# A fused scan-and-experts kernel: decay factors in PSUM, all output adds on VectorE, routing one-hots on ScalarE

## The chip, the cores and the metric
The kernel runs on one core of a Trainium2 chip. The metric is device time in microseconds (us) of one execution. Before the change three runs gave 1816.24, 1816.93 and 1818.41; their median is 1816.93 us.

The core's engines are TensorE (PE for matmuls, PEld for its weight loads), VectorE (DVE), ScalarE (ACT) and GpSimd (POOL); SyncE (SP) issues most DMAs. SBUF is the on-chip memory of 128 partitions, PSUM the accumulator memory of eight banks, each 512 fp32 wide.

## What is computed
x has 8 batches of T = 1024 tokens with D = 256 channels. Two residual blocks, cut to what matters here:

```
# block 1, on layernorm(x): a recurrence over t with N = 8 states per channel
dt = soft_clamp(softplus(x @ W_dt.T + b_dt), .001, .1, .5); Bp = x @ W_B.T; Cp = x @ W_C.T
dA = exp(soft_clamp(dt * A, -8, 8, .5))            # tanh, then exp
h  = h * dA + (dt * x) * Bp                        # for each of N states
if t % 10 == 0: h = h * min(20 / (norm(h) + 1e-8), 1)
y  = sum over n of h[n] * Cp[n] + D_param * x
# block 2, on layernorm(x): 15 experts, top 3 per token, and a shared expert
scores = softmax(xt @ gate_w.T); topk_w, topk_idx = top_k(scores, 3)
a = gelu(g) * xh * mult; yexp = a @ fc2.T + b2     # [xh, g] = xt @ fc1.T + b1, per expert
hs = xt @ s_fc1_w.T + s_fc1_b                      # shared expert, FS = 512
ys = (gelu(hs[FS:]) * hs[:FS] * s_mult) @ s_fc2_w.T + s_fc2_b
```

## The kernel before
All is fp32. Four stages follow each other: the projections of block 1 (0 to 155 us of the profile), the scan (155 to 819), routing and the second half of the shared expert (819 to 1162), the experts (from 1162). The change touches the second and the third. Each engine has its own list of instructions, written out by hand in Python loops; semaphores order them across engines. Nothing is scheduled automatically.

**Scan stage.** The work is cut into 64 units j = (batch b, state n). A unit has the 256 channels as two halves of 128 partitions (k = 0, 1) and 1024 tokens along the row. ScalarE makes the decay factors in SBUF (`tanhs` L591, then `exps` L596 in place, in buffers z that alternate). GpSimd makes the state's input u in two pieces (L713: g times a broadcast row of B, written to `state`). DVE runs the recurrence with one scan instruction per half (`scan` L831, over `state` in place). PE transposes the states in eight blocks of 128 tokens (`turn` L739, two records each) into two alternating PSUM banks. Five of the eight blocks DVE multiplies with C and adds to the accumulator (`add_y` L841); three blocks ScalarE multiplies (`scale_y` L606) and PE sums in PSUM by products with the identity (`sum_y` L749, L754), which DVE takes over once a batch (`take_sum` L850). The accumulator y_acc is shown as `y_acc` or `arena_dt`, since the third of its buffers lies there. The test of the norm uses every tenth state: ScalarE squares it (L621), GpSimd adds it up (`add_square` L688), PE sums it, DVE compares it (`check` L820).

Spread over the same units, some ten behind, runs the front of block 2 for 13 of 16 groups of 512 tokens, one group each four units: DVE takes mean and variance (`measure` L858, L862), GpSimd the reciprocal root (`rstds` L694 to L701), ScalarE normalises (`normalise` L633), PE transposes (`turn_xn2` L786), ScalarE copies out (`copy_xnT` L641), PE forms one quarter of the shared expert's first product per unit in two halves (`fc1` L768, banks GATE and XS), which ScalarE (`keep_gate` L626) and DVE (`keep_x` L869) copy out and a DMA stores; PE forms the logits (L775), DVE keeps them (L875).

**Routing stage.** 16 groups pass through slots s. The hidden rows come back from memory in a ring of four (`hidr`, the fourth shown as `arena_x`). ScalarE takes the gelu (L1806), DVE and GpSimd multiply two quarters each (`glu` L1955, L1614), PE forms fc2 (L1741), DVE adds it to the residual rows xm (`add_out` L1961), to which GpSimd has added the bias (L1607). DVE finds the three best experts of each token (L1879 to L1899) and counts them (`choose` L1908); PE turns counts into ranks (L1697, L1702), DVE makes row numbers (`rows` L1913 to L1930; L1918 reads the rank bank). DVE then makes one-hots of a token's slot (L1938) and column (L1942), GpSimd multiplies the choice's number into the slot one-hot (`numbers` L1620), PE multiplies both (`place` L1712). For the last three groups the front of block 2 runs here (L1861, L1596, L1784, L1731).

## Time and profile before
| | |
|---|---|
| median of three runs | 1816.93 us |
| the profiled execution | 1823.57 us |
| its span on the core | 1821.8 us |
| its mean granted TensorE clock | 0.918 |

Busy time of each engine by stage, in us, from the same trace:

| stage, us | PE | DVE | ACT | POOL | PEclk |
|---|---|---|---|---|---|
| 0 to 154.8 | 113.81 | 83.93 | 117.74 | 114.13 | 0.97 |
| 154.8 to 819 (664.20) | 507.24 | 561.62 | 453.67 | 611.67 | 0.88 |
| 819 to 1162 (343.00) | 247.99 | 252.68 | 71.15 | 169.11 | 0.86 |
| 1162 to 1821.8 (659.80) | 632.13 | 379.40 | 246.88 | 408.27 | 0.98 |

PEclk is the granted clock of TensorE as a share of full speed. In the scan stage GpSimd and DVE are both busy most of the time, and a busy engine here may be one that is held up inside its instruction; the durations of single instructions tell which. The last stage is filled by PE.

### The profile page before, as it was taken

How to read it: one execution, taken by the hardware profiler on the slowest of the kernel's cores; microseconds unless marked ns; L12 is line 12 of the kernel's file. 1: busy time of each engine (PE TensorE's matmuls, PEld its weight loads, DVE VectorE, ACT ScalarE, POOL GpSimd, SP SyncE). 2: the span in 40 equal slices, each digit the busy share in tenths (PEclk: the TensorE clock that was granted, in tenths of full speed). 3: DMA queues.
4: the chain of work that ended last, by engine and by line, in shares of the span. 5: the costliest groups of instructions: out<-in, count | busy, mean ns of one | idle time of the engine just before them, and what ended most of it. 6: DMA issues, size and time to landing. Idle time of an engine off the chain costs nothing. (4 is left out here: it accounts for less than half of the span.)

```text
span 1821.8 us, 25551 instructions
## 1 busy us (share of the span) xinstructions
PE 1501.2 (82%) x6120; PEld 962.4 (53%) x6120; DVE 1277.6 (70%) x2347; ACT 889.4 (49%) x1543; POOL 1303.2 (72%) x889
## 2 busy tenths in 40 slices
PE   6882657888797878782788878699999999999995
PEld 2431434545454545452566657466666666666663
DVE  5665788798797979783878787444566666666665
ACT  6886757668686858652222221133333333333332
POOL 6887999898989989863454664266666666666663
PEclk9995768899998989895899888799999999999998
DMA  3744132636364453426877665223444454545454
GB/s 139 271 162 164 47 127 70 219 105 215 105 226 131 133 174 104 150 90 223 301 283 247 244 210 185 93 88 135 132 159 165 154 171 148 173 145 175 148 173 143
DMA packets 98875, 297.33 MB, mean 163 GB/s; under 512 B 18097, under 2 KB 19121, under 8 KB 98609
## 3 DMA queue, kind: packets, MB, share of 16 engines
q1 hardware_dynamic: 74512, 223.44, 35.8%
q0 software_dynamic: 19968, 54.55, 8.7%
q10 hardware_dynamic: 4256, 17.71, 2.9%
q8 instruction: 60, 0.98, 0.2%
q14 instruction: 79, 0.64, 0.1%
HBM read 183.98 MB, written 111.67 MB: 162 GB/s over the span
## 5 line engine op out<-in xcount | busy, mean ns | idle before, releaser
L713 POOL TENSOR_TENSOR state<-arena_x,b_all 128x1024 f32<-128x1024 f32 x128 | 411.6, 3233 | 31.2 <-issue 25.9
L831 DVE TENSOR_TENSOR_SCAN state<-arena_x,state 128x1024 f32<-128x1024 f32 x128 | 372.6, 2912 | 39.7 <-POOL state L713 39.7
L2183 PE MATMUL bank<-arena_dt,xgT 128*128 x832 | 393.8, 596 | 0.1
L739 PE MATMUL bank<-ident,state 128*128 128x128 f32 x1024 | 196.3, 324 | 164.7 <-DVE y_acc L841 58.9
L2148 POOL DMA_INDIRECT choice_out<-ye,ids x208 | 205.7, 989 | 163.6 <-DVE ye L2283 160.2
L739 PEld LDWEIGHTS bank<-ident,state 128*128 128x128 f32 x1024 | 159.1, 212 | 257.1 <-DVE state L831 133.1
L2269 DVE TENSOR_TENSOR hid<-bank,arena_x 128x512 f32<-128x512 f32 x208 | 143.8, 691 | 184.2 <-PE bank L2183 184.2
L2139 POOL DMA_INDIRECT xg<-x_norm,tokens x208 | 202.3, 973 | 70.7 <-issue 60.9
L2249 ACT ACTIVATE gluT<-bank 128x256 f32<-128x256 f32 x208 | 79.7, 383 | 321.7 <-PE bank L2192 317.1
L2200 PE MATMUL bank<-arena_x,gluT 128*128 x832 | 213.9, 380 | 0.0
L768 PE MATMUL bank<-arena_x,arena_dt 128*128 128x512 f32 x416 | 201.8, 609 | 0.0
L2183 PEld LDWEIGHTS bank<-arena_dt,xgT 128*128 128x128 f32 x832 | 142.8, 192 | 100.6 <-issue 100.5
L2200 PEld LDWEIGHTS bank<-arena_x,gluT 128*128 128x128 f32 x832 | 142.0, 191 | 10.7
L2283 DVE TENSOR_TENSOR ye<-bank,b 128x256 f32<-128x256 f32 x208 | 88.3, 424 | 83.0 <-PE bank L2200 82.7
L591 ACT ACTIVATE arena_x<-arena_dt,a_neg 128x1024 f32<-128x1024 f32 x128 | 139.9, 1147 | 0.0
L596 ACT ACTIVATE arena_x<-arena_x 128x1024 f32<-128x1024 f32 x128 | 135.3, 1058 | 0.0
L606 ACT ACTIVATE scaled<-bank,c_tok 128x256 f32<-128x256 f32 x192 | 76.7, 471 | 119.6 <-PE bank L739 119.5
L841 DVE SCALAR_TENSOR_TENSOR y_acc<-bank,c_tok,y_acc 128x256 f32<-128x256 f32 x240 | 100.6, 466 | 44.2 <-PE bank L739 43.9
L1741 PE MATMUL bank<-sw,sglu 128*128 128x256 f32 x512 | 118.6, 386 | 0.0
L2192 PEld LDWEIGHTS bank<-ident,glu 128*128 128x128 f32 x416 | 58.4, 141 | 110.5 <-issue 107.1
L2237 ACT ACTIVATE act_g<-hid 128x256 f32<-128x256 f32 x208 | 86.6, 417 | 53.6 <-DVE hid L2269 53.6
L768 PEld LDWEIGHTS bank<-arena_x,arena_dt 128*128 128x128 f32 x416 | 77.6, 198 | 55.1 <-issue 52.8
(221 smaller groups left out, 2564.3 us busy)
## 6 DMA issues: line engine op xcount, KB each, us to landing
b_all<-bc_rows SPq DMA_DIRECT2D x64, 512.0 KB, 4.4
...
```

The lines of the kernel that those rows point to most:

```text
L591: act.activation(z[j % 2][:, k, :], dtT4[:, k, b % KEEP, :], ACT.Tanh, scale=a_neg[:, k, n:n + 1]).then_inc(tanh_made, 1)
L596: act.activation(z[j % 2][:, k, :], z[j % 2][:, k, :], ACT.Exp, scale=DA_HALF / SHARP)\
L713: pool.tensor_tensor(state[j % STATES][:, :, here], gT4[:, :, b % KEEP, here], b_all[j % BUFS][:, here].unsqueeze(1).to_broadcast([P, KD, ...
L739: last = pe.transpose(bank[:, TURN + (BY_PE * j + q) % 2, i * D + k * P:i * D + (k + 1) * P], state[j % STATES][:, k, t // GT * CH + t % G ...
L768: last = pe.matmul(bank[:, (GATE, XS)[h], :], sw1[:, k, (FS, 0)[h] + i * P:(FS, 0)[h] + (i + 1) * P], xnT[g % 2][:, k, :], start=(k == 0), ...
L831: dve.tensor_tensor_scan(h, z[j % 2][:, k, :], h, 0.0, ALU.mult, ALU.add).then_inc(scanned, 1)
L1741: last = pe.matmul(bank[:, (6, 2)[p], i * D:(i + 1) * D], sglu[j % 2][:, k, (2 * p + i) * P:(2 * p + i + 1) * P], sw2[:, k, :], start=(k = ...
L2139: pool.indirect_dma_start(out=xg[c][:], out_offset=None, in_=x_norm, in_offset=bass.IndirectOffsetOnAxis(ap=tokens[:, j:j + 1], axis=0))\
L2148: pool.indirect_dma_start(out=choice_out, out_offset=bass.IndirectOffsetOnAxis(ap=ids[:, j:j + 1], axis=0), in_=ye[c][:], in_offset=None). ...
L2183: last = pe.matmul(bank[:, 2 + s, :], xgT[s][:, k, :], w1[:, k, ds(e_no * (2 * F), 2 * F)], start=(k == 0), stop=(k == KD - 1))
L2200: last = pe.matmul(bank[:, 6 + s, 0:D], gluT[s][:, k, :], w2[:, k, ds(e_no * D, D)], start=(k == 0), stop=(k == F // P - 1))
L2269: dve.tensor_tensor(hid[s][:], bank[:, 2 + s, :], b1[:, ds(e_no * (2 * F), 2 * F)], ALU.add).then_inc(hid_made, 1)
```

## The change
In the scan stage the tanh goes to one SBUF buffer and the exp to PSUM banks 0 to 3, from where the scan reads it. DVE adds all eight turned blocks; `scale_y`, `sum_y` and `take_sum` go. Both halves of `fc1` use one bank, one after the other, and ScalarE copies both; the transposes of xn2, the logits and the norms share bank 7. `normalise` moves from ScalarE to GpSimd. In the routing stage DVE forms all glu products; the residual rows are copied to PSUM by ScalarE and fc2 accumulates onto them; ScalarE makes the slot one-hots, number included, with twelve small instructions per half; SyncE's first loads come in another order.

```diff
-z = [in_arena(arena_x, free_x, KD * T).rearrange("p (k t) -> p k t", k=KD) for _ in range(2)]
+tanh_z = in_arena(arena_x, free_x, KD * T).rearrange("p (k t) -> p k t", k=KD)
...
-TURN, SUM, SUM_SQ, GATE, XS, XN_TURN = 0, 2, 3, 4, 5, 6
-STEPS = ((0, 1), (2, 3), (4, 5), (6,), (7,))
-ON_DVE, ON_ACT = (0, 1, 4), (2, 3)
-BY_DVE, BY_ACT, BY_PE = len(ON_DVE), len(ON_ACT), len(STEPS)
...
-norms_in_psum = bank[:, SUM_SQ, D:D + NORMS]
+def decay(k):
+    return bank[:, 2 * k:2 * k + 2, :].rearrange("p b t -> p (b t)")
+TURN, FC, SHARED = 4, 6, 7
+STEPS = ((0, 1), (2, 3), (4, 5), (6, 7))
+BY_PE = len(STEPS)
...
+        wait(act, decay_made, 2 * j)
...
-            wait(act, scanned, 2 * (j - 2) + k + 1)
-            act.activation(z[j % 2][:, k, :], dtT4[:, k, b % KEEP, :], ACT.Tanh,
-                           scale=a_neg[:, k, n:n + 1]).then_inc(tanh_made, 1)
+            last = act.activation(tanh_z[:, k, :], dtT4[:, k, b % KEEP, :], ACT.Tanh, scale=a_neg[:, k, n:n + 1])
+        last.then_inc(tanh_made, 1)
...
     def exps(j, k):
-        act.wait_ge(tanh_made, 2 * j + k + 1)
-        act.activation(z[j % 2][:, k, :], z[j % 2][:, k, :], ACT.Exp, scale=DA_HALF / SHARP)\
-           .then_inc(decay_made, 1)
...
+        act.wait_ge(tanh_made, j + 1)
+        wait(act, scanned, 2 * (j - 1) + k + 1)
+        act.activation(decay(k), tanh_z[:, k, :], ACT.Exp, scale=DA_HALF / SHARP).then_inc(decay_made, 1)
...
-        act.wait_ge(off_made, g + 1)
...
-    def copy_xnT(g):
...
-        act.activation(xnT[g % 2], bank[:, XN_TURN:XN_TURN + KD, :], ACT.Copy).then_inc(xnT_made, 1)
+        act.activation(hid[q % HIDS][:, 0, :], bank[:, FC, :], ACT.Copy).then_inc(gate_kept, 1)
...
+    def keep_x(q):
+        i = q % KS
+        act.wait_ge(x_done, q + 1)
+        act.activation(hid[q % HIDS][:, 1, :], bank[:, FC, :], ACT.Identity, bias=sbx[:, i:i + 1])\
+           .then_inc(x_kept, 1)
+    def copy_xnT(g, k):
+        act.wait_ge(xn2_turned, KD * g + k + 1)
+        if k == 0:
+            wait(act, x_done, KS * (g - 1))
+            wait(act, logits_done, g - 1)
+        act.activation(xnT[g % 2][:, k, :], bank[:, SHARED, :], ACT.Copy).then_inc(xnT_made, 1)
...
     for j in range(UNITS):
         b, n = j // N, j % N
+        for q in slot_at(j - 2):
+            keep_x(q)
         if j + 1 < UNITS:
             tanhs(j + 1)
             exps(j + 1, 0)
-        if j > 0:
-            scale_y(j - 1, 2)
-            scale_y(j - 1, 3)
+        for g in group_at(j, COPIED):
+            copy_xnT(g, 0)
+        for q in slot_at(j - 1):
+            keep_gate(q)
         if j + 1 < UNITS:
             exps(j + 1, 1)
-        for q in slot_at(j - 1):
-            keep_gate(q)
         square(j)
...
         for g in group_at(j, COPIED):
-            copy_xnT(g)
+            copy_xnT(g, 1)
...
+    def normalise(g):
...
+        for i in range(GT):
+            last = pool.tensor_scalar(xn2[g % 2][:, i, :], y_acc[g // 2 % ACCS][:, g % 2 * GT + i, :],
+                                      rstd[g % 2][:, i:i + 1], off[g % 2][:, i:i + 1], ALU.mult, ALU.add)
+        last.then_inc(xn2_made, 1)
...
         for g in group_at(j, ROOTED):
             rstds(g)
+            normalise(g)
...
     def turn(j, q):
         pe.wait_ge(scanned, 2 * (j + 1))
-        if q == 0:
-            wait(pe, y_scaled, BY_ACT * j)
-        elif q == 1:
-            wait(pe, y_added, BY_DVE * j)
-        elif q == 4:
-            pe.wait_ge(y_scaled, BY_ACT * j + 1)
-        else:
-            pe.wait_ge(y_added, BY_DVE * j + q - 1)
+        wait(pe, y_added, BY_PE * j + q - 1)
...
-    def sum_y(j):
...
-    def fc1(q, h, done, kept):
...
-        pe.wait_ge(xnT_made, g + 1)
-        wait(pe, kept, q)
+        if h == 0:
+            pe.wait_ge(xnT_made, KD * (g + 1))
+            wait(pe, x_kept, q)
+        else:
+            pe.wait_ge(gate_kept, q + 1)
         for k in range(KD):
-            last = pe.matmul(bank[:, (GATE, XS)[h], :], sw1[:, k, (FS, 0)[h] + i * P:(FS, 0)[h] + (i + 1) * P],
+            last = pe.matmul(bank[:, FC, :], sw1[:, k, (FS, 0)[h] + i * P:(FS, 0)[h] + (i + 1) * P],
...
-        last.then_inc(done, 1)
...
-        for k in range(KD):
-            for i in range(GT):
-                last = pe.transpose(bank[:, XN_TURN + k, i * P:(i + 1) * P], xn2[g % 2][:, i, k * P:(k + 1) * P],
-                                    ident[:])
+        wait(pe, norms_checked, (KS * g + TURNED) // N)
+        for i in range(GT):
+            last = pe.transpose(bank[:, SHARED, i * P:(i + 1) * P], xn2[g % 2][:, i, k * P:(k + 1) * P], ident[:])
...
     for j in range(UNITS):
         turn(j, 0)
         turn(j, 1)
-        if j > 0:
-            sum_y(j - 1)
-            if j % N == 0:
-                add_squares(j // N - 1)
+        if j > 0 and j % N == 0:
+            add_squares(j // N - 1)
         for q in slot_at(j):
-            fc1(q, 0, gate_done, gate_kept)
+            fc1(q, 0)
+        for g in group_at(j, TURNED):
+            turn_xn2(g, 0)
         turn(j, 2)
         turn(j, 3)
+        for g in group_at(j, TURNED):
+            turn_xn2(g, 1)
         for q in slot_at(j):
-            fc1(q, 1, x_done, x_kept)
-        turn(j, 4)
-        for q in slot_at(j):
-            if q % KS < 2:
-                logits(q // KS, 2 * (q % KS))
-        for g in group_at(j, TURNED):
-            turn_xn2(g)
-    sum_y(UNITS - 1)
+            fc1(q, 1)
+            if q % KS == 1:
+                logits(q // KS)
...
         h = state[j % STATES][:, k, :]
-        dve.tensor_tensor_scan(h, z[j % 2][:, k, :], h, 0.0, ALU.mult, ALU.add).then_inc(scanned, 1)
+        dve.tensor_tensor_scan(h, decay(k), h, 0.0, ALU.mult, ALU.add).then_inc(scanned, 1)
...
         scan(j, 1)
         if j > 0:
-            add_y(j - 1, 4)
+            add_y(j - 1, 2)
+            add_y(j - 1, 3)
         if n == 1 and b > 0:
             check(b - 1)
-            take_sum(b - 1)
-        for q in slot_at(j - 1):
-            keep_x(q)
...
-for q in range(HIDS):
...
+    load_hid(0)
...
+load_hid(1)
 sp.dma_start(sw2[:], s_fc2_t.rearrange("(k p) f -> p k f", p=P)).then_inc(s_loaded, 16)
-sp.dma_start(sb2[:], s_fc2_b.partition_broadcast(P)).then_inc(s_loaded, 16)
+load_x2(0)
+load_xm(0)
+load_hid(2)
+load_hid(3)
 sp.dma_start(gate[:], gate_t.rearrange("(k p) e -> p k e", p=P)).then_inc(gate_loaded, 16)
 sp.dma_start(sw1[:], s_fc1_t.rearrange("(k p) f -> p k f", p=P)).then_inc(gate_loaded, 16)
-load_x2(0)
...
     for s in range(SLOTS_ALL):
-        if s < GROUPS:
-            glu(KS * s + 1)
-            glu(KS * s + 3)
-            add_bias(s)
-        if 0 <= s - 2 < GROUPS:
-            numbers(s - 2)
         for n in late_at(s, 0):
             if n > 0:
...
-        pe.wait_ge(numbers_in, 2 * g + h + 1)
+        pe.wait_ge(slots_hot, 2 * g + h + 1)
...
     def fc2(j, p):
-        pe.wait_ge(glu_on_dve, 2 * (j + 1))
-        pe.wait_ge(glu_on_pool, 2 * (j + 1))
-        wait(pe, acc_made, 2 * (j - 1) + p + 1)
+        pe.wait_ge(s_scaled, 1)
+        pe.wait_ge(glu_made, KS * (j + 1))
+        pe.wait_ge(rows_in, 2 * j + p + 1)
         for i in range(2):
             for k in range(KS):
                 last = pe.matmul(bank[:, (6, 2)[p], i * D:(i + 1) * D],
                                  sglu[j % 2][:, k, (2 * p + i) * P:(2 * p + i + 1) * P], sw2[:, k, :],
-                                 start=(k == 0), stop=(k == KS - 1))
+                                 start=False, stop=(k == KS - 1),
+                                 skip_group_check=True)
...
+    def rows_into(j, p):
+        act.wait_ge(xm_loaded[j % 2], 16 * (j // 2 + 1))
+        if j == 0:
+            act.wait_ge(banks_whole, 2)
+        wait(act, acc_made, 2 * (j - 1) + p + 1)
+        act.activation(bank[:, (6, 2)[p], :].rearrange("p (i d) -> p i d", i=2),
+                       xm[j % 2][:, 2 * p:2 * p + 2, :], ACT.Copy).then_inc(rows_in, 1)
...
+    def one_hot(g, h):
...
+        for m in range(HK):
+            last = act.activation(slot_hot[h][:, m, :], number[:, 0:P], ACT.Abs, scale=-1.0,
+                                  bias=slot_block[g % 4][:, 0, h * HK + m:h * HK + m + 1])
+        last.then_inc(distances, 1)
+        act.wait_ge(distances, 2 * g + h + 1)
+        for m in range(HK):
+            at = h * HK + m
+            last = act.activation(slot_hot[h][:, m, :], slot_hot[h][:, m, :], ACT.Relu,
+                                  scale=minus_no[g % 4][:, at:at + 1], bias=choice_no[g % 4][:, at:at + 1])
+        last.then_inc(slots_hot, 1)
...
-    for s in range(GROUPS):
-        gelu(KS * s)
-        gelu(KS * s + 1)
-        gelu(KS * s + 2)
+    for s in range(SLOTS_ALL):
+        if s < GROUPS:
+            gelu(KS * s)
+            gelu(KS * s + 1)
+        if 0 <= s - 1 < GROUPS:
+            rows_into(s - 1, 0)
+            rows_into(s - 1, 1)
+        if 0 <= s - 2 < GROUPS:
+            one_hot(s - 2, 0)
+        if s < GROUPS:
+            gelu(KS * s + 2)
...
-        gelu(KS * s + 3)
+        if s < GROUPS:
+            gelu(KS * s + 3)
+        if 0 <= s - 2 < GROUPS:
+            one_hot(s - 2, 1)
...
+                                 choice_all[:, ds(g * GK, GK)], ALU.mult, ALU.add).then_inc(no_made, 1)
...
+        dve.tensor_scalar(minus_no[g % 4][:], choice_no[g % 4][:], -1.0, None, ALU.mult)
...
     def hots(g, h):
...
         dve.tensor_tensor(
-            slot_hot[h], number[:, 0:P].unsqueeze(1).to_broadcast([P, HK, P]),
-            slot_block[g % 2][:, 0, h * HK:(h + 1) * HK].unsqueeze(2).to_broadcast([P, HK, P]), ALU.is_equal)\
-            .then_inc(slots_hot, 1)
-        dve.tensor_tensor(
             column_hot[h], number[:, 0:COLS].unsqueeze(1).to_broadcast([P, HK, COLS]),
             column[g % 2][:, h * HK:(h + 1) * HK].unsqueeze(2).to_broadcast([P, HK, COLS]), ALU.is_equal)\
...
     def add_out(j, p):
...
-        dve.tensor_tensor(xm[j % 2][:, 2 * p:2 * p + 2, :], xm[j % 2][:, 2 * p:2 * p + 2, :],
-                          bank[:, (6, 2)[p], :].rearrange("p (i d) -> p i d", i=2), ALU.add).then_inc(acc_made, 1)
+        dve.tensor_tensor(xm[j % 2][:, 2 * p:2 * p + 2, :], bank[:, (6, 2)[p], :].rearrange("p (i d) -> p i d", i=2),
+                          sb2[:].unsqueeze(1).to_broadcast([P, 2, D]), ALU.add).then_inc(acc_made, 1)
...
-    measure(0)
...
         if s < GROUPS:
             three_best(s)
             choose(s)
+        if s == 0:
+            measure(0)
+        if s < GROUPS:
             glu(KS * s)
+            glu(KS * s + 1)
...
         if s < GROUPS:
             glu(KS * s + 2)
+            glu(KS * s + 3)
```

VectorE in the scan stage, two units, the second with a measured group; before (`arena_x` is the decay, `arena_dt` the accumulator):

```order
L831 SCALAR_TENSOR_TENSOR state<-arena_x,state 128x1024
L841 SCALAR_TENSOR_TENSOR arena_dt<-bank,c_tok,arena_dt 128x256
L869 TENSOR_SCALAR arena_dt<-bank,sbx 128x512
L858 BN_STATS stats<-y_acc 128x6 x4
L862 BN_AGGR meanvar_0<-stats 128x2 x4
L831 SCALAR_TENSOR_TENSOR state<-arena_x,state 128x1024
L841 SCALAR_TENSOR_TENSOR arena_dt<-bank,c_tok,arena_dt 128x256 x4
```

and after (the decay is now `bank`):

```order
L809 SCALAR_TENSOR_TENSOR state<-bank,state 128x1024
L818 SCALAR_TENSOR_TENSOR arena_dt<-bank,c_tok,arena_dt 128x256 x4
L827 BN_STATS stats<-y_acc 128x6 x4
L831 BN_AGGR meanvar_0<-stats 128x2 x4
L809 SCALAR_TENSOR_TENSOR state<-bank,state 128x1024
L818 SCALAR_TENSOR_TENSOR arena_dt<-bank,c_tok,arena_dt 128x256 x4
```

The scan is the same instruction with another source; each scan is now followed by four adds, where before it was four and one, and the copy of a half of fc1 has left DVE.

GpSimd in the scan stage, a unit with a group; before:

```order
L713 TENSOR_TENSOR state<-arena_x,b_all 128x2x512 x2
L688 TENSOR_TENSOR state_sq<-state_sq,sq_one 128x206
L694 TENSOR_SCALAR rstd_0<-meanvar_0 128x4
L696 TENSOR_SCALAR minus_mean<-meanvar_0 128x4
L697 TENSOR_TENSOR rstd_0<-rstd_0,minus_half 128x4
L701 TENSOR_TENSOR off_0<-minus_mean,rstd_0 128x4
```

and after:

```order
L674 TENSOR_TENSOR state_sq<-state_sq,sq_one 128x206
L680 TENSOR_SCALAR rstd_0<-meanvar_0 128x4
L682 TENSOR_SCALAR minus_mean<-meanvar_0 128x4
L683 TENSOR_TENSOR rstd_0<-rstd_0,minus_half 128x4
L687 TENSOR_TENSOR off_0<-minus_mean,rstd_0 128x4
L694 TENSOR_SCALAR arena_x<-arena_dt,rstd_0,off_0 128x256 x4
```

Four instructions of 256 columns are added behind the small ones.

ScalarE in a slot of the routing stage; before (`arena_x<-bank` are the copies of a late group's fc1):

```order
L1806 ACTIVATE hidr<-hidr,sb 128x512 x3
L1798 ACTIVATE arena_x<-bank 128x512
L1800 ACTIVATE arena_x<-bank,sb 128x512
L1806 ACTIVATE arena_x<-arena_x,sb 128x512
L1832 DMA arena_dt<-in_fc_t 128x2x960
```

and after:

```order
L1767 ACTIVATE hidr<-hidr,sb 128x512 x2
L1745 ACTIVATE bank<-xm 128x512 x2
L1754 ACTIVATE b<-b,slot_block 128x128 x6
L1760 ACTIVATE b<-b,choice_no,minus_no 128x128 x6
L1767 ACTIVATE hidr<-hidr,sb 128x512
L1735 ACTIVATE arena_x<-bank 128x512
L1737 ACTIVATE arena_x<-bank,sb 128x512
L1767 ACTIVATE arena_x<-arena_x,sb 128x512
L1754 ACTIVATE b<-b,slot_block 128x128 x6
L1760 ACTIVATE b<-b,choice_no,minus_no 128x128 x6
```

Two copies to PSUM and 24 small instructions have come in between the gelus; here `b` is the one-hot buffer.

## Rows read from the trace of the kernel before
**Rows 1.** One line's instructions: count, min/median/max ns, first and last start.
```profile
L831 DVE TENSOR_TENSOR_SCAN state<-arena_x,state x128: 2252/2834/4386, 163.2 to 805.1; 128x1024 f32<-128x1024 f32 x128
...
L713 POOL TENSOR_TENSOR state<-arena_x,b_all x128: 2331/2392/4373, 158.5 to 793.7; 128x1024 f32<-128x1024 f32 x128
```
**Rows 2.** Windows: length; busy PE, PEld, DVE, ACT, POOL; PEclk, DMA share, GB/s.
```profile
568.00:582.20 14.20, 5.83 (x19) 4.00 (x20) 7.47 (x9) 7.77 (x13) 13.89 (x10) 0.73 0.40 109
...
557.00:639.40 82.40, 67.23 (x278) 42.16 (x277) 71.10 (x86) 59.11 (x85) 77.22 (x34) 0.94 0.45 141
```
**Rows 3.** Timeline, DVE, one half unit: start, us, instruction.
```profile
603.03 2.26 DVE L831 TENSOR_TENSOR_SCAN state<-arena_x,state 128x1024 f32<-128x1024 f32 x1
605.20 1.63 DVE L841 SCALAR_TENSOR_TENSOR arena_dt<-bank,c_tok,arena_dt 128x256 f32<-128x256 f32 x4
606.76 2.28 DVE L831 TENSOR_TENSOR_SCAN state<-arena_x,state 128x1024 f32<-128x1024 f32 x1
```
**Rows 4.** Timeline, DVE and POOL together.
```profile
590.93 2.38 POOL L713 TENSOR_TENSOR state<-arena_x,b_all 128x1024 f32<-128x1024 f32 x1 [2.38 <-issue]
...
591.52 1.02 DVE L850 TENSOR_TENSOR y_acc<-y_acc,bank 128x512 f32<-128x512 f32 x2
...
593.12 2.35 DVE L831 TENSOR_TENSOR_SCAN state<-arena_x,state 128x1024 f32<-128x1024 f32 x1
593.28 2.60 POOL L688 TENSOR_TENSOR state_sq<-state_sq,sq_one 128x206 f32<-128x206 f32 x1
```
**Rows 5.** Groups of one batch, 557 to 639.4: busy us, mean ns, idle before.
```profile
L606 ACT ACTIVATE scaled<-bank,c_tok 128x256 f32<-128x256 f32 x24 | 9.6, 473 | 12.0 <-PE bank L739 12.0
...
L688 POOL TENSOR_TENSOR state_sq<-state_sq,sq_one 128x206 f32<-128x206 f32 x7 | 10.3, 1469 | 0.0
...
L633 ACT ACTIVATE arena_x<-y_acc,off,rstd 128x256 f32<-128x256 f32 x8 | 4.1, 597 | 10.3 <-POOL off L701 10.3
...
L858 DVE BATCH_NORM_STATS2 stats<-y_acc 128x6 f32<-128x256 f32 x8 | 2.8, 404 | 0.0
```
**Rows 6.** Timeline, PE, at two granted clocks.
```profile
318.32 1.23 PE L739 MATMUL bank<-ident,state 128*128 128x128 f32 x8 [0.24 <-DVE state L831]
320.68 1.88 PE L768 MATMUL bank<-arena_x,arena_dt 128*128 128x512 f32 x4
...
325.18 3.45 PE L768 MATMUL bank<-arena_x,arena_dt 128*128 128x512 f32 x4
...
335.08 1.91 PE L739 MATMUL bank<-ident,state 128*128 128x128 f32 x8
```
**Rows 7.** Groups of the routing stage, 826 to 1162.
```profile
L1620 POOL TENSOR_TENSOR b<-b,choice_no 128x768 f32<-128x768 f32 x32 | 61.6, 1932 | 31.9 <-DVE b L1938 31.9
...
L1955 DVE TENSOR_TENSOR sglu<-hidr 128x512 f32<-128x512 f32 x32 | 35.4, 1107 | 4.2 <-ACT hidr L1806 4.0 <-issue 0.3
L1806 ACT ACTIVATE hidr<-hidr,sb 128x512 f32<-128x512 f32 x48 | 34.0, 719 | 142.3 <-DMA hidr<-hid_rows 130.9 <-DMA sb<-in_s_fc_b 11.3
...
L1961 DVE TENSOR_TENSOR xm<-xm,bank 128x512 f32<-128x512 f32 x32 | 21.5, 679 | 30.9 <-PE bank L1741 27.6 <-POOL xm L1607 3.3
```
**Rows 8.** Timeline of one slot, PE and DVE.
```profile
1037.58 2.81 PE L1712 MATMUL bank<-b 128*120 128x128 f32 x24
1040.23 3.62 PE L1741 MATMUL bank<-sw,sglu 128*128 128x256 f32 x16
1044.40 3.68 PE L1741 MATMUL bank<-sw,sglu 128*128 128x256 f32 x16
...
1055.88 0.68 DVE L1955 TENSOR_TENSOR sglu<-hidr 128x512 f32<-128x512 f32 x1
```
**Rows 9.** One line's instructions, DVE, one in each slot.
```profile
L1918 DVE COPY b<-bank x16: 135/140/141, 858.5 to 1124.2; 15x1 f32<-15x1 f32 x16
```
**Rows 10.** Groups of ScalarE, whole span.
```profile
L458 ACT ACTIVATE mag_in<-bank,bdt_in 128x512 f32<-128x512 f32 x32 | 20.0, 676 | 17.6 <-DVE arena_dt L338 16.5 <-POOL arena_dt L291 1.1
```
**Rows 11.** Waits at the start of the routing stage, 826 to 862.
```profile
DVE statsb L1861 <- DMA arena_x<-x_mid: 16.8, 1, 16.8
```

More of the change, by code:

```diff
@@ L500, in model_kernel @@
             sq_one = [sb(f"sq_one{s}", [P, KD, NORMS]) for s in range(2)]
-            scaled = [sb(f"scaled{s}", [P, 3 * D]) for s in range(2)]
             ACCS = 3
@@ L668, in _ @@
                             make_dt(b + 1)
-                    scale_y(UNITS - 1, 2)
-                    scale_y(UNITS - 1, 3)
+                    for q in slot_at(UNITS - 2):
+                        keep_x(q)
                     for q in slot_at(UNITS - 1):
                         keep_gate(q)
+                        keep_x(q)
                 @block.gpsimd
@@ L774, in logits @@
+                    def logits(g):
+                        wait(pe, norms_checked, (KS * g + FIRST_SLOT + 1) // N)
+                        for i in range(GT):
                             for k in range(KD):
-                                last = pe.matmul(bank[:, XN_TURN, i * (E + 1):i * (E + 1) + E], xnT[g % 2][:, k, i * P:(i + 1) * P],
+                                last = pe.matmul(bank[:, SHARED, i * (E + 1):i * (E + 1) + E], xnT[g % 2][:, k, i * P:(i + 1) * P],
                                                  sgate[:, k, :], start=(k == 0), stop=(k == KD - 1))
-                        if first > 0:
-                            last.then_inc(logits_done, 1)
@@ L780, in turn_xn2 @@
[L780 removed]
+                        last.then_inc(logits_done, 1)
+                    def turn_xn2(g, k):
                         pe.wait_ge(xn2_made, g + 1)
[L782 removed]
+                        wait(pe, xnT_made, KD * g + k)
                         wait(pe, logits_kept, g)
[L784 to L787 removed]
+                        wait(pe, norms_checked, (KS * g + TURNED) // N)
+                        for i in range(GT):
+                            last = pe.transpose(bank[:, SHARED, i * P:(i + 1) * P], xn2[g % 2][:, i, k * P:(k + 1) * P], ident[:])
@@ L863, in measure @@
                         last.then_inc(ag_made, 1)
-                    def keep_x(q):
-                        i = q % KS
-                        dve.wait_ge(x_done, q + 1)
-                        wait(dve, hid_stored[q % HIDS], 16 * (q // HIDS))
-                        dve.tensor_scalar(hid[q % HIDS][:, 1, :], bank[:, XS, :], sbx[:, i:i + 1], None, ALU.add)\
-                           .then_inc(x_kept, 1)
                     def keep_logits(g):
@@ L896, in _ @@
                             keep_logits(g)
-                    for q in ON_DVE:
+                    for q in range(BY_PE):
                         add_y(UNITS - 1, q)
-                    for q in slot_at(UNITS - 1):
-                        keep_x(q)
                     for g in range(EARLY):
@@ L971, in _ @@
                             load(j // N - 2 + ACCS)
[L972 removed]
+                        for g in group_at(j - LATER, NORMALISED + 1):
                             store_xn2(g)
@@ L1436, in model_kernel @@
             HK, COLS = GK // 2, E * RING_COLS
+            minus_no = [sb(f"minus_no{c}", [P, GK]) for c in range(4)]
             row_i = sb("row_i", [P, GK], I32)
```

137 lines of the change are left out of this document (42 added, 95 removed).

## The prediction, made before the changed kernel ran
> **What bounds the kernel now.** I read the busy times by stage first. The scan stage is the longest of those that the change touches, with GpSimd busy 77.2 of a batch's 82.4 us and VectorE 71.1 [rows 2]. Then I asked of the two long instructions how long they take when nothing disturbs them. A scan takes 2.25 us at its shortest and 2.83 at the median; GpSimd's product takes 2.33 at its shortest, 2.39 at the median and up to 4.37 [rows 1]. The timeline of both engines tells why. Add_square is a GpSimd instruction of 206 columns; one that starts just behind a scan takes 2.60 us [rows 4], and seven of them 1.47 in the mean [rows 5]. Two DVE additions from PSUM (`take_sum`, 512 and 256 columns, one row for both) lie wholly inside a GpSimd product, and that product takes its undisturbed 2.38 [rows 4]. So a DVE scan with both sources in SBUF and a GpSimd instruction take turns; a DVE instruction that has one source in PSUM doesn't hold GpSimd up. Taking turns costs a batch 16 scans of 2.26 [rows 3] plus 16 products of 2.35 (between 2.33 and 2.39, rows 1), 73.8 us, plus GpSimd's small work: 82.4 is nearly that sum. This is the bound of the stage.
>
> The Trainium skill says it as a rule (page "SBUF — State Buffer", section "Who interferes with whom"): VectorE and GpSimd share a pair of ports, and an instruction of VectorE with two SBUF sources locks it. By that rule, the trace agrees, with the 2.60 us of rows 4.
>
> A second loss is in rows 2 and 5: once in this batch ScalarE stands 10.3 us at `normalise`, waiting for GpSimd's `off`; the unit around it takes 14.2 us at a granted clock of 0.73.
>
> **The scan stage, part by part.** The scan's decay comes from PSUM, so the turns end. What is left is DVE's own work. Four adds and one scan take 3.73 us from start to start where DVE doesn't wait (603.03 to 606.76, rows 3); the changed unit has two such halves, 7.46. From first to last scan there are 63.5 units: 473.7. To that come 13 measured groups. Four stats of 0.40 [rows 5] and the aggregates behind them (an estimate, 0.15) are 1.75: 22.8. I add 4 for the norm tests and the logits' copies, and 13 for waits (0.2 a unit, my allowance for what the semaphores cost). Sum 514. Before it was 805.1 - 163.2 = 641.9 [rows 1]. The stage gains 128.
>
> The price of a scan from PSUM is in no row. Below: 0, as for the two additions from PSUM, 768 columns in 1.02 us [rows 4], which is no slower per column than an add of two SBUF sources, 0.68 for 512 [rows 8]. Above: the median of today's disturbed scans, 2.83, if PSUM slows it as much: 0.57 x 128 = +73. Below nothing: if what limits the scan is reading two rows through one side, each could fall to as little as half, 1.13 us, and DVE would gain up to 144; ScalarE, GpSimd or PE would then be last (rival e). I take 0, nearest to the additions of rows 4.
>
> The Trainium skill has a rule against this (page "VectorE: DVE Perf Modes", section "The TRN2 errata — SBUF-src ops pay a fixed extra latency per instruction"): its formula has 62 more cycles for a PSUM source, an estimate of 0.065 us an instruction. For 128 scans that would be +8 us and the total 1681 instead of 1673. The trace does not show such a step: 0.679 in the mean with a PSUM source [rows 7] against 0.68 [rows 8].
>
> Do the others keep up with 63.7 us a batch (8 x 7.46 and some 4)? ScalarE: 59.1 busy [rows 2], less 9.6 for `scale_y` and 4.1 for `normalise` [rows 5], plus 8 copies of 0.68 for `keep_x` (nearest row: 512 columns from PSUM, rows 10): 51. `keep_x` and `keep_gate` now stand in turn in one bank. In a hand schedule of a unit, PE issues the second half of fc1 about 6.3 us after the last scan ended and the next first half needs the bank 2 us later, so PE has a few tenths to spare. GpSimd: 16 x 2.35 = 37.6; seven adds of squares fall back to their undisturbed 0.6 (estimated: 206 columns at the product's 2.35 per 1024, plus a start), 4.3; times_dt twice 2.35; small ones 4; `normalise` is new, four instructions of 256 columns twice a batch, between 0.6 each (the product's rate) and 1.2 (twice that), 4.8 to 9.6. Sum 55 to 60, so GpSimd fits beside DVE and u is ready before it is asked for. PE: turns and fc1. At the full clock of 2.4 GHz 8 turned blocks are two rows of 1.2 and fc1 two of 1.88, 6.2 us a unit; at 1.2 GHz they are 1.9 and 3.45 [rows 6], 10.7. It fits at the full clock only. The removed waits of PE for `scale_y` bring its turns closer together, so I count on a clock no lower than now. If this cover went, for a quarter of the units say, they would take 3.2 more each: +51.
>
> The 10.3 us wait of ScalarE goes too: `normalise` stands on GpSimd behind its own `off`. It is late there only if the measured group ends after GpSimd's next products; turn_xn2 stands before the next turns in PE's list, so lateness of more than some 3 us would hold PE and then DVE. This is inside the 13 us allowance; its bounds are 0 and 14 x 2.
>
> **The routing stage.** A slot takes (1124.2 - 858.5) / 15 = 17.7 us [rows 9]. Its chain: place 2.8, fc2 3.6 and 3.7 [rows 8] on PE, then DVE's add_out, the three best, the counts and glu before the rank comes and place can start again. DVE gets two more glus of 0.68 (one lies beside PE's work) and the sign change of 0.1 to 0.2: +0.8 on the chain. Taken away are `numbers` on GpSimd, 1.93 twice between slot one-hot and place; the DVE slot one-hots; and the stretching of DVE by GpSimd, 1.11 for a glu that takes 0.68 alone [rows 7, 8]. If all of it lay on the chain, a slot would gain some 3; if none, lose 0.8. Most of it lies beside place and fc2, 10.1 us. I take -1.0: 16.7 to 17, and -14 for the groups. ScalarE must fit in: four gelus 2.9 [rows 7], two copies to PSUM 1.4 and, in most slots, two copies of fc1 1.4 [rows 10]; 24 small ones. Their nearest rows are 0.473 for 256 columns [rows 5] and 0.676 for 512, so 0.37 for 128 by the slope: 8.9; with scale and bias by partition, 0.597 for 256 [rows 5], up to 0.5: 10.5. Sum 14.6 to 16.2. It fits under 16.7, barely.
>
> At the start DVE stood 16.8 us for the first late group's rows [rows 11]; that load now goes ahead of five others, and choosing comes first. Between 0 and 16.8, I take -6. At the end nothing hides the last two groups' one-hots: 12 small instructions, 4.5 to 5.3 us a half, where GpSimd's part was 1.93 [rows 7] and DVE's about half of that: +4 (bounds 0 and 8). Stage: -16.
>
> **Sum.** 1823.6 - 128 - 16 = 1679.6 for a profiled execution; the runs' median is 6.6 below the profiled one, so 1673.
>
> **Rivals.**
> (a) *The port stays.* If a scan with one SBUF source and an SBUF result still takes turns with GpSimd, the bound is today's sum, and `normalise` adds 4.8 to 9.6 us of GpSimd to each of seven batches, +34 to +67, middle 50; the removed waits on `off` give back perhaps 12 of it: about 1817 - 16 + 38 = 1839, slower. It decides as soon as products stay at 3.2 in the mean. Against it: rows 4. For it: the scan is another kind of instruction than an addition.
> (b) *PE at half clock.* Fewer matmuls of identity sums and DVE as pace-maker could leave PE idler; at 1.2 GHz and 10.7 us a unit the stage would be 63.5 x 10.7 = 680, +38 instead of -128: 1817 + 38 - 16 = 1839. For it: 0.73 in the late unit of rows 2. Against: PE would be busy 6.2 of 7.7 us, as now.
> (c) *ScalarE bounds the slots.* If the small instructions take 0.55 each, a slot is 19 us: +1.3 instead of -1 in 14 slots, and the tail longer: about 1705.
> (d) *The scan is slower from PSUM*: up to 1747, as above; half of it 1710.
> (e) *The scan is faster from PSUM*: then ScalarE, PE or GpSimd bound at about 7.2 a unit: 1645 to 1655.
>
> **Chances.** Forecast 0.66, (a) 0.05, (b) 0.03, (c) 0.13, (d) 0.08, (e) 0.05. The likeliest case's own range is 1655 to 1700 (waits 0 to 30, routing -25 to +10). The range for 8 in 10 takes in (e), (c) and half of (d): 1646 to 1725. What a measurement of this kernel can tell from no change is about 0.2%, 3.6 us. Only (a) and (b) can be slower, 0.08 together; of that 0.01 goes to their milder forms within the 0.2%, and with 0.01 of (d) that makes same 0.02, slower 0.07, faster 0.91.
>
> **What would show it.** In the changed profile: scans near 2.26 also where GpSimd works; products near 2.35 throughout, mean below 2.5; add_square near 0.6; scan starts 7.5 us apart per unit and first to last scan near 514; GpSimd with idle time that it did not have; PEclk of the stage not below 0.88; `normalise` 0.6 to 1.2 each and no wait of PE on it above 3 us; slots 16.5 to 17 apart by the copy of ranks; small ScalarE instructions 0.35 to 0.5. It is wrong if products stay above 3 us (a), if turns of eight take 1.9 in most units (b), if PE waits for the slot one-hots (c), or if no scan is under 2.5 (d).

## The result

Four runs of the changed kernel gave 1677.75 to 1685.01 us, median 1680.57. Before, over the runs on the same chips, the median was 1817.67. The ratio is 0.9245, 95% interval 0.9217 to 0.9273: 137 us or 7.5% faster. The forecast was 1673, its range 1646 to 1725. The profiled execution took 1683.1 us, with a span of 1681.4 at a granted clock of 0.921.

The head of the profile after, with busy times in us and instruction counts:

```profile
span 1681.4 us, 25339 instructions
PE 1416.6 (84%) x5868; PEld 908.3 (54%) x5868; DVE 1162.8 (69%) x2487; ACT 974.5 (58%) x1780; POOL 968.9 (58%) x861
```

The lines that answer to [rows 1], from the changed kernel's trace (count, min/median/max ns, first and last start), with two short GpSimd lines and the copy of the ranks, which answers to [rows 9]:

```profile
L809 DVE TENSOR_TENSOR_SCAN state<-bank,state x128: 2253/2276/2292, 162.6 to 666.5; 128x1024 f32<-128x1024 f32 x128
...
L708 POOL TENSOR_TENSOR state<-arena_x,b_all x128: 2340/2368/2396, 157.9 to 652.6; 128x1024 f32<-128x1024 f32 x128
...
L674 POOL TENSOR_TENSOR state_sq<-state_sq,sq_one x56: 615/629/658, 176.4 to 669.5; 128x206 f32<-128x206 f32 x56
...
L694 POOL TENSOR_SCALAR arena_x<-y_acc,rstd,off x36: 554/560/568, 246.4 to 636.5; 128x256 f32<-128x256 f32 x36
...
L1890 DVE COPY b<-bank x16: 134/140/141, 712.8 to 981.5; 15x1 f32<-15x1 f32 x16
```

Look at minimum and maximum first. Before, a scan took anything from 2252 to 4386 ns and a product 2331 to 4373; now no scan is more than 2% and no product more than 3% above its minimum. In this stage the scans and the products no longer hold each other up. The lines of the scan and of the ranks, with those of before, also divide the 140.4 us by which the span shrank:

| stretch | before | after | difference | forecast |
|---|---|---|---|---|
| start to first scan | 163.2 | 162.6 | -0.6 | 0 |
| first to last scan | 641.9 | 503.9 | -138.0 | -128 |
| last scan to first copy of ranks | 53.4 | 46.3 | -7.1 | -6 |
| first to last copy of ranks (15 slots) | 265.7 | 268.7 | +3.0 | -14 |
| from there to the end | 697.6 | 699.9 | +2.3 | +4 |

The timeline of VectorE after, one unit and a half (start, us):

```profile
604.28 2.28 DVE L809 TENSOR_TENSOR_SCAN state<-bank,state 128x1024 f32<-128x1024 f32 x1
606.48 1.63 DVE L818 SCALAR_TENSOR_TENSOR y_acc<-bank,c_tok,y_acc 128x256 f32<-128x256 f32 x4
608.03 0.21 DVE L837 COPY arena_dt<-bank 128x60 f32<-128x60 f32 x1
608.16 2.28 DVE L809 TENSOR_TENSOR_SCAN state<-bank,state 128x1024 f32<-128x1024 f32 x1
610.36 1.63 DVE L818 SCALAR_TENSOR_TENSOR y_acc<-bank,c_tok,y_acc 128x256 f32<-128x256 f32 x4
611.91 2.28 DVE L809 TENSOR_TENSOR_SCAN state<-bank,state 128x1024 f32<-128x1024 f32 x1
```

From 608.16 to 611.91 is half a unit, 3.75 us, with no idle time printed behind any line. The windows of the changed kernel (length; busy PE, PEld, DVE, ACT, POOL; PEclk, DMA share, GB/s), of some nine units and of the whole stage:

```profile
557.00:626.00 69.00, 60.95 (x260) 36.79 (x258) 68.78 (x107) 55.71 (x68) 58.19 (x44) 0.98 0.55 184
...
154.80:690.00 535.20, 418.02 (x1786) 266.07 (x1787) 511.84 (x788) 393.83 (x465) 420.77 (x310) 0.87 0.51 174
```

VectorE is busy 68.78 of 69.00 us: it is the bound. PE is next, 60.95. In [rows 2] it was GpSimd with 77.22 of 82.40, part of that time held up inside its instructions.

### The profile page after: what moved, and what is told of

Read it like the earlier page. It is cut to its first block and busy times, and to the rows that moved or that the text cites. A ratio compares the mean times of both kernels' runs of the same rounds, so it can differ in the third digit from the quotient of the medians.

```text
span 1681.4 us, 25339 instructions
## 1 busy us (share of the span) xinstructions
PE 1416.6 (84%) x5868; PEld 908.3 (54%) x5868; DVE 1162.8 (69%) x2487; ACT 974.5 (58%) x1780; POOL 968.9 (58%) x861
## 5 line engine op out<-in xcount | busy, mean ns | idle before, releaser
L708 POOL TENSOR_TENSOR state<-arena_x,b_all 128x1024 f32<-128x1024 f32 x128 | 301.2, 2368 | 56.2 <-issue 43.0
L809 DVE TENSOR_TENSOR_SCAN state<-bank,state 128x1024 f32<-128x1024 f32 x128 | 291.1, 2275 | 5.3 <-POOL state L708 4.9
L728 PE MATMUL bank<-ident,state 128*128 128x128 f32 x1024 | 185.9, 323 | 90.5 <-DVE y_acc L818 54.2
L728 PEld LDWEIGHTS bank<-ident,state 128*128 128x128 f32 x1024 | 154.7, 212 | 166.0 <-DVE state L809 105.8
L750 PE MATMUL bank<-arena_x,arena_dt 128*128 128x512 f32 x416 | 208.2, 624 | 24.3 <-ACT arena_dt L619 14.7
L597 ACT ACTIVATE bank<-arena_x 128x1024 f32<-128x1024 f32 x128 | 131.5, 1028 | 110.9 <-DVE state L809 108.8
L818 DVE SCALAR_TENSOR_TENSOR y_acc<-bank,c_tok,y_acc 128x256 f32<-128x256 f32 x384 | 156.8, 468 | 1.6 <-PE bank L728 1.3
L750 PEld LDWEIGHTS bank<-arena_x,arena_dt 128*128 128x128 f32 x416 | 73.2, 196 | 83.9 <-issue 68.8
L1676 PEld LDWEIGHTS bank<-sw,sglu 128*128 128x128 f32 x512 | 97.2, 195 | 18.5 <-issue 6.3
```

The lines of the kernel that those rows point to most:

```text
L708: pool.tensor_tensor(state[j % STATES][:, :, here], gT4[:, :, b % KEEP, here], b_all[j % BUFS][:, here].unsqueeze(1).to_broadcast([P, KD, ...
L728: last = pe.transpose(bank[:, TURN + (BY_PE * j + q) % 2, i * D + k * P:i * D + (k + 1) * P], state[j % STATES][:, k, t // GT * CH + t % G ...
L750: last = pe.matmul(bank[:, FC, :], sw1[:, k, (FS, 0)[h] + i * P:(FS, 0)[h] + (i + 1) * P], xnT[g % 2][:, k, :], start=(k == 0), stop=(k == ...
L809: dve.tensor_tensor_scan(h, decay(k), h, 0.0, ALU.mult, ALU.add).then_inc(scanned, 1)
L818: last = dve.scalar_tensor_tensor(y_acc[b % ACCS][:, t, :], bank[:, TURN + (BY_PE * j + q) % 2, i * D:(i + 1) * D], c_tok[:, b * TB + t, n ...
L1676: last = pe.matmul(bank[:, (6, 2)[p], i * D:(i + 1) * D], sglu[j % 2][:, k, (2 * p + i) * P:(2 * p + i + 1) * P], sw2[:, k, :], start=Fals ...
```

## The experiments

Ratios are to the kernel before in the same job, with 95% intervals, since the chips differ a little. Sums inside the kernel are from the traces.

**1. Only the scan stage changed.** The edit is the whole diff of the scan stage, with the routing stage of before.

> The changed scan stage with the routing stage of before. The profile of the changed kernel puts first to last scan at 503.9 us against 641.9 before, so my theory (the whole gain is in the scan stage) gives 1817.7 - 138 = 1680, within 4 us of the changed kernel. The rival, that the routing stage gave its forecast 16 us as well and something else took them back, gives about 1696.

Measured: 1679.57 us, ratio 0.9239 (0.9210 to 0.9267), so no different from the whole change (0.9245, 0.9217 to 0.9273). The gain is all in the scan stage.

**2. Only the routing stage changed.**

> The scan stage of before with the changed routing stage. Theory: the start gains about 7 us, the steady slots about 0.6 each, and one stall of 12 us, where four long GpSimd instructions (`scale_w2`, 3.2 to 3.8 us each) now run back to back and four short VectorE instructions wait for them, takes it back: 1817.7 - 2 = 1816, 1812 to 1820. Rival (my forecast for this part): -16, 1802.

Measured: 1819.15 us, ratio 1.0005 (0.9992 to 1.0018). My -16 for this part is excluded; no change it is.

**3. The decay back in SBUF, all else as changed.**

```diff
+            decay_z = in_arena(arena_x, free_x, KD * T).rearrange("p (k t) -> p k t", k=KD)
...
             def decay(k):
-                return bank[:, 2 * k:2 * k + 2, :].rearrange("p b t -> p (b t)")
+                return decay_z[:, k, :]
```

> The changed kernel with one difference: the exp writes the decay to an SBUF buffer of the same size and the scan reads it there; all waits are the same. If the source in PSUM is what ended the turns between VectorE and GpSimd, scans go back to a median of 2.8 us or more, GpSimd's products to a mean above 3, and the stage is again at least 16 x 2.26 + 16 x 2.37 + 5 x 0.63 + 8 x 0.56 and the rest, 84 us or more a batch: about 640 to 680 for the stage, 1820 to 1860 in all. If instead the gain came from the rest (no identity sums, normalise moved, fewer waits), the scans stay near 2.3 and the time stays below 1720.

Measured: 1853.14 us, ratio 1.0191 (1.0164 to 1.0219). This one line makes 172 us and puts the kernel above the one before. In its trace (lines by source, then one row of the waits: us in total, times, longest; then the groups of scans and products in the stage: busy us, mean ns, idle before; then the stage as a window):

```profile
L810 DVE TENSOR_TENSOR_SCAN state<-arena_x,state x128: 2256/2629/9565, 160.2 to 838.7; 128x1024 f32<-128x1024 f32 x128
...
L709 POOL TENSOR_TENSOR state<-arena_x,b_all x128: 2332/2392/4375, 155.4 to 830.1; 128x1024 f32<-128x1024 f32 x128
...
L695 POOL TENSOR_SCALAR arena_x<-y_acc,rstd,off x36: 549/555/2527, 274.8 to 806.9; 128x256 f32<-128x256 f32 x36
...
PE bank L769 <- POOL arena_x L695: 55.3, 7, 9.0
...
L810 DVE TENSOR_TENSOR_SCAN state<-arena_x,state 128x1024 f32<-128x1024 f32 x128 | 393.8, 3078 | 52.2 <-POOL state L709 52.0
...
L709 POOL TENSOR_TENSOR state<-arena_x,b_all 128x1024 f32<-128x1024 f32 x127 | 412.8, 3274 | 32.1 <-issue 30.9 <-POOL arena_x L668 1.2
...
160.20:841.00 680.80, 435.50 (x1756) 280.17 (x1756) 607.08 (x752) 386.62 (x454) 636.42 (x299) 0.80 0.38 129
```

and the scans of the changed kernel, for comparison:

```profile
L809 DVE TENSOR_TENSOR_SCAN state<-bank,state 128x1024 f32<-128x1024 f32 x128 | 291.1, 2275 | 5.3 <-POOL state L708 4.9
```

The long maxima are back, on `normalise` too (2527 ns instead of 568). Six scans were held for about 9.55 us each; the one at 685.0 us starts just behind a GpSimd instruction, and three products run beside it before it ends. The median scan is 2.63 and not above 2.8 as I had written, but the median hides the stall: the mean is 3.08 against 2.28, and that of the products is 3.27, above 3 as expected. Scans run over 678.5 us, 174.6 more than in the changed kernel. Of these, 103 us are longer scans, 47 are VectorE's waits for GpSimd's u (52.0 against 4.9), and 22 its waits for PE's turns (26.0 against 4.2). PE stood for VectorE and for `normalise` (55 us, seven times, up to 9), and the granted clock of the stage was 0.80 against 0.87; what the lower clock cost VectorE would show in those last 22 us. Against the kernel before the scans run 36.6 us longer. So the source in PSUM is what ended the turns, and the rest of the change without it is a loss.

**4. The four long GpSimd instructions of the routing stage spread out.** The slot that grew can be seen in the changed kernel's timeline of VectorE:

```profile
826.12 3.13 DVE L1858 COPY all_best<-best 128x12 f32<-128x12 f32 x1
829.17 0.16 DVE L1859 CAST best_f<-best_at 128x12 f32<-128x12 uint32 x1
829.36 3.03 DVE L1864 SCALAR_TENSOR_TENSOR choice_no<-best_f,choice_all 128x12 f32<-128x12 f32 x1
832.31 0.33 DVE L1867 TENSOR_TENSOR arena_x<-expert_no,best_f 128x180 f32<-128x180 f32 x1
832.68 3.46 DVE L1872 TENSOR_SCALAR minus_no<-choice_no 128x12 f32<-128x12 f32 x1
836.05 0.37 DVE L1874 TENSOR_REDUCE arena_x<-arena_x 128x60 f32<-128x180 f32 x1
836.46 3.45 DVE L1880 TENSOR_TENSOR seen<-seen,arena_x 128x15 f32<-128x15 f32 x4
```

and beside it, on GpSimd:

```profile
825.62 13.62 POOL L1568 TENSOR_TENSOR arena_x<-arena_x,wmul 128x2048 f32<-128x2048 f32 x4
```

Three instructions of 12 columns take 3.0 to 3.5 us where they take 0.17 in other slots, and the four of 15 columns take 3.45 where they take 0.81. The extra time is 11.7 us in all, one piece for each of GpSimd's four. Before, GpSimd was paced by its own glus and these four started 18 to 20 us apart (1011.0, 1028.9, 1049.1 and 1066.7 in the trace of before). With its glus gone, GpSimd stands 71 us for the statistics of the last late group and then issues the four in a row. The edit:

```diff
                         if 0 <= s - 9 < 4:
                             pool.wait_ge(w2_loaded, 16 * (1 + W2N))
+                            pool.wait_ge(hots_made, 2 * (s - 2) + 1)
                             scale_w2(s - 9)
```

> The changed kernel with one wait added: each of the four GpSimd instructions of `scale_w2` waits in its slot until VectorE has made the first column one-hot, just before VectorE itself waits some 4 us for ScalarE's gelu. If the bunched `scale_w2` costs 12 us on VectorE's short instructions, the time falls by 10 to 13, to about 1669; the slot of 29.5 us becomes one of 17 to 18. If the long slot has another cause, nothing changes (1679 to 1682).

Measured: 1666.89 us, ratio 0.9169 (0.9144 to 0.9194), 13.7 less than the changed kernel. The line of the ranks, against 268.7 us above, and the four instructions:

```profile
L1891 DVE COPY b<-bank x16: 134/139/141, 711.3 to 967.7; 15x1 f32<-15x1 f32 x16
...
L1568 POOL TENSOR_TENSOR arena_x<-arena_x,wmul x4: 3177/3392/3605, 852.9 to 902.7; 128x2048 f32<-128x2048 f32 x2, 128x1792 f32<-128x1792 f32 x2
```

The slots take 256.4 us, 17.1 each, and the four instructions take as long as ever. They cost nothing where VectorE is waiting anyway. So this stall took 12.3 us, close to the 11.7 counted above, and without it the change gives the slots -9.3 against [rows 9], where I had -14.

**5. The gelus ahead of the one-hots,** on top of experiment 4.

```diff
+                        if s < GROUPS:
+                            gelu(KS * s + 2)
+                            gelu(KS * s + 3)
                         if 0 <= s - 2 < GROUPS:
                             one_hot(s - 2, 0)
-                        if s < GROUPS:
-                            gelu(KS * s + 2)
...
-                        if s < GROUPS:
-                            gelu(KS * s + 3)
```

> As spread_w2 (1666.9), and ScalarE takes the gelus of the third and fourth quarter ahead of the first slot one-hots instead of behind them. VectorE waits 4.0 us in nearly every slot for such a gelu. Theory: this wait lies beside fc2 on PE, which is busy 220 of 256 us of these slots, so the wait goes and the time stays: 1664 to 1669. Rival: the one-hots on ScalarE lengthen the slot, and 1 us or more a slot comes back: 1652 or less.

Measured: 1659.97 us, ratio 0.9125 (0.9108 to 0.9143). This is between the two expectations. The intervals of 4 and 5 touch (0.9144 and 0.9143); the traces are clearer:

```profile
L1890 DVE COPY b<-bank x16: 136/139/140, 711.3 to 958.6; 15x1 f32<-15x1 f32 x16
...
DVE xm L1930 <- PE bank L1677: 70.4, 25, 3.9
```

The slots take 247.3 us, 9.1 less: 0.6 each in the mean, but not evenly. Five slots lost 1.5 to 4.1 us, the tenth went from 16.2 to 17.8, and the last five did not change. VectorE's waits for the gelus, 45.2 and 12.9 us in these slots of experiment 4, have turned into waits for fc2 on PE (70.4 here, 17.7 there). About a sixth of what was removed came back. Slot by slot in the timelines, it is the first of two `add_out`, 0.69 us, which now lies beside fc2 and stood behind it before, and in some up to 1.0 us by which VectorE had come late to it. My theory was right on where the wait goes and wrong in making it worth nothing: ScalarE's one-hots were on the path with 0.6 us a slot in the mean.

**6. `normalise` back on ScalarE.**

> The changed kernel with `normalise` back on ScalarE, in the unit where it stood before, behind exps and square. Theory: in a stage that runs at VectorE's pace the place of normalise is nearly free; ScalarE has 141 us to spare, its four instructions end some 4.1 us after a scan pair, and PE reaches turn_xn2 about 3.7 us after it: 0 to 0.5 us a group, 1680 to 1687. Rival: as in the kernel before, the wait for GpSimd's `off` stops ScalarE and with it the units, 2 to 3 us for each of 13 groups: 1706 to 1720.

Measured: 1701.70 us, ratio 0.9338 (0.9319 to 0.9357). Both expectations were wrong: 21 us more, and no wait for `off` among its waits. One place in its timeline (ACT and PE, then DVE):

```profile
317.84 0.58 ACT L627 ACTIVATE arena_x<-y_acc,off,rstd 128x256 f32<-128x256 f32 x1
...
318.33 1.99 ACT L576 ACTIVATE arena_dt<-arena_dt,tanh_bias 128x2048 f32<-128x2048 f32 x1
...
320.22 0.66 ACT L619 ACTIVATE arena_dt<-bank,sbx 128x512 f32<-128x512 f32 x1
...
321.03 3.75 PE L751 MATMUL bank<-arena_x,arena_dt 128*128 128x512 f32 x4 [3.19 <-ACT arena_dt L619]
...
326.52 1.66 DVE L819 SCALAR_TENSOR_TENSOR arena_dt<-bank,c_tok,arena_dt 128x256 f32<-128x256 f32 x4 [4.07 <-PE bank L729]
```

Read downwards: ScalarE does the last of four normalise instructions, then the clamp of dt, and only then `keep_x` (L619), which empties the one bank of fc1. PE waits 3.19 us for it; the fc1 behind takes 3.75 for four and not 1.88, at a granted clock of 0.50 in that stretch; the turns come later, and VectorE stands 4.07. The cause is the single bank: ScalarE has time to spare on the whole, but `keep_x` has to come in time. I had counted ScalarE's sum and the path of `normalise`, not who queues behind it. That `keep_x` alone explains all 21 us is read from the trace (PE waits 37.0 us for it in the scan stage, 14.7 in the changed kernel), not tried.

**7. An eighth of the adds moved off VectorE.** ScalarE multiplies the eighth block into SBUF, GpSimd adds it.

```diff
+                    def scale_last(j):
+                        b, n = j // N, j % N
+                        act.wait_ge(y_added, BY_PE * (j + 1))
...
+                        act.activation(scaled[j % 2][:], bank[:, TURN + (BY_PE * j + 3) % 2, D:2 * D], ACT.Copy,
+                                       scale=c_tok[:, b * TB + 7, n:n + 1]).then_inc(y_scaled, 1)
...
+                        pool.tensor_tensor(y_acc[b % ACCS][:, 7, :], y_acc[b % ACCS][:, 7, :], scaled[j % 2][:], ALU.add)\
+                            .then_inc(last_added, 1)
```

> The changed kernel, but of the eight turned blocks VectorE adds seven; ScalarE multiplies the eighth with C into SBUF (0.47 us) and GpSimd adds it to the accumulator (about 0.7). If VectorE alone sets the pace of the scan stage, each of 64 units loses one add of 0.39: -25, 1655 to 1659. If PE, ScalarE or GpSimd stands close behind, or the added waits (PE waits for ScalarE's copy before it turns into that bank) cost as much, it stays above 1670.

Measured: 1672.93 us, ratio 0.9187 (0.9168 to 0.9206). It gains, but 9.5 us in the stage (162.4 to 656.8 from first to last scan, 494.4) and not 25. Ordinary units fell from 7.5 to 7.1 us as they should; in five of the eight batches one or two such units rose to between 8.4 and 9.6.

**8. The same add left out.** The output then lacks the eighth block's share of y.

> The changed kernel without the add of the eighth turned block (it leaves that block's share of y out and puts nothing in its place). share_block saved 9.5 us of the stage where 25 were expected: its ordinary units fell from 7.5 to 7.1 us, but two or three units of a batch rose to 9 to 10. If that rise comes from what share_block adds (ScalarE's multiply, PE's wait for it, GpSimd's add), the stage here is 503.9 - 25 = 479 and the time 1656. If PE with its turns, fc1, logits and xn2 transposes is itself the bound of those units, the stage is 490 to 495 and the time 1667 to 1672.

Measured: 1659.90 us, ratio 0.9124 (0.9100 to 0.9149). The scan lines of both:

```profile
L809 DVE TENSOR_TENSOR_SCAN state<-bank,state x128: 2255/2279/2291, 160.3 to 644.4; 128x1024 f32<-128x1024 f32 x128
```

```profile
L837 DVE TENSOR_TENSOR_SCAN state<-bank,state x128: 2256/2281/2315, 162.4 to 656.8; 128x1024 f32<-128x1024 f32 x128
```

The stage takes 484.1 us here. Against 503.9, leaving the add out saves 20 of the 25 us that VectorE's busy time loses. Ordinary units fell by the full 0.4, so VectorE is the bound there. The missing 5 us lie in a few units after the third batch has begun: VectorE's waits for PE's turns are 7.5 us (4.2 in the changed kernel), and PE stands 32.7 us (24.3) until ScalarE has emptied the one bank of fc1. What comes next behind VectorE is this chain through PE and the bank; how much of it is PE's own work is not shown. The 10 us of the stage between the two runs are the price of what experiment 7 adds.

**9. Experiments 4 and 7 together.**

> share_block and spread_w2 together. They touch different stages, so the savings add: 1680.6 - 25 - 13.7 = 1642. Above 1655 if the block's add saves nothing.

Measured: 1657.82 us, ratio 0.9112 (0.9096 to 0.9128). 1642 was missed for the reason of experiment 7. With its measured 9.5 in place of 25 the sum is 1657.4.

**10. Experiments 4, 5 and 7 together.**

> share_block, spread_w2 and gelu_first together. Their savings lie in different places: 1657.8 - 7 = 1651, 1647 to 1655. If the shorter slots of gelu_first only moved a wait that the other two move as well, 1657 or more.

Measured: 1648.37 us, ratio 0.9069 (0.9048 to 0.9089), within the range expected: 32 us faster than the changed kernel, the fastest of all.

## Why the prediction held, and the step that did not

**What bounds the kernel: right.** Taking turns between scans with two SBUF sources and GpSimd was the bound. Experiment 3 puts one source back and gets it back, with all waits unchanged. The Trainium skill (page "SBUF — State Buffer", section "Who interferes with whom") has it as a rule: a VectorE instruction with two SBUF inputs contends with a GpSimd instruction that reads SBUF. By that rule, the trace agrees: with one source in PSUM the longest product is 2396 ns, with both in SBUF 4375.

**The unit at VectorE's pace: right.** 7.46 was forecast, 7.5 is what most units take. Units with a measured group take 9.2, which is the 7.5 and 1.7 (I had 1.75).

**The size of the stage: 10 us too careful.** 514 against 503.9. The term at fault is the 13 us for waits: between the first and the last scan the trace names 4.2 us of VectorE's waits, two for turns (its 4.9 for u ended where the first scan began). The other terms fit: 0.04 more in each unit is made up by the first, which has no adds yet and takes 4.59.

**The scan's price from PSUM: right at 0.** 2.276 at the median, 2.253 at the shortest, against 2.252 before and the 2.26 and 2.28 of [rows 3]. The 62 further cycles that the Trainium skill counts for a PSUM source (page "VectorE: DVE Perf Modes", section "The TRN2 errata — SBUF-src ops pay a fixed extra latency per instruction") would have made an estimated +8 us. They are not there: the shortest scans of the two kernels differ by 1 ns.

**GpSimd and PE as cover: right in ordinary units, tight at the one bank.** GpSimd's instructions came out near the low ends (normalise 0.56, squares 0.63). PE was busy 60.95 of 69 us. I had given it "a few tenths" to spare, and ordinary units indeed followed VectorE down by 0.4 in experiment 8. What I had not priced is what happens when ScalarE empties the bank of fc1 late: experiments 6 to 8 show PE, and then VectorE, standing for it.

**The routing stage: wrong.** Forecast -16, got -1.8 (-7.1 + 3.0 + 2.3). The start was right at -7.1 for -6; VectorE's wait of [rows 11] fell from 16.8 to 7.6 us. The step that failed is "I take -1.0: 16.7 to 17, and -14 for the groups". Of the 17 us between -14 and +3, 12.3 are the bunched `scale_w2`, which experiment 4 takes away. I had listed the stretching of VectorE by GpSimd as something that only goes. I did not ask what the one GpSimd line left in the stage would do once the work that spaced it was gone. The other 4.7 are the size of the slot's gain, in the mean 0.6 and not 1.0. The window of the 15 slots points to why (length; busy PE, PEld, DVE, ACT, POOL), in the kernel before:

```profile
858.50:1124.20 265.70, 216.26 (x1038) 171.32 (x1036) 211.86 (x564) 63.26 (x95) 147.94 (x85) 0.90 0.71 250
```

and in experiment 4:

```profile
711.30:967.70 256.40, 219.71 (x1044) 172.39 (x1043) 147.49 (x578) 188.29 (x460) 16.89 (x12) 0.92 0.70 246
```

VectorE lost 64 us of busy time, GpSimd 131, and the slots 9. PE did the same work before and after, 216 to 220 us of these windows, and had been as full as VectorE before. I had not taken this row. That PE's share of the chain is what held the gain down is argued from it; no run made PE's part shorter.

The chain also had place at 2.8 us in every slot. In experiment 4 it takes 2.8 to 2.9 in six of the 13 slots that have one and 4.3 to 5.5 in seven; two slots in a row (PE):

```profile
883.12 2.88 PE L1647 MATMUL bank<-b 128*120 128x128 f32 x24 [0.38 <-DVE b L1891]
...
899.28 4.55 PE L1647 MATMUL bank<-b 128*120 128x128 f32 x24 [2.16 <-DVE b L1891]
```

The first slot takes 16.2 us at a granted clock of 1.00, the second 17.8 at 0.90, where PE had stood 2.16 us for the ranks. The kernel before has six such long place steps too, so this is no new loss, but a sum from one slot's 2.8 misses it.

**The total: closer than its terms.** The stage came out 10 us shorter than forecast and the slots 17 longer; the smaller terms add -3.4, and the profiled run lay 2.5 us above the median where I had taken off 6.6. Together this makes 1680.6 instead of 1673. That two misses of 10 and 17 us leave 8 is in part luck.

**The rivals.** (a) did not come, and experiment 3 gives its price: the scans run 36.6 us longer than before, where (a) had 38. Its total of 1839 lies below the 1853 measured because it counted the routing stage's -16. (b) did not: PEclk is 0.98 in the full units and 0.87 in the stage, 0.01 under what I had asked for. (c) came in a mild form: one-hots took 0.39 and 0.48 us each, inside the 0.37 to 0.5 forecast, and cost 0.6 a slot in the mean by experiment 5. (d) and (e) did not.
